# First attention: maximum taken off the raw scores before the transposition, one exponential per head from PSUM

**Profiler page.** How to read it: one execution, slowest core, us unless ns; L and a number is a source line. 1 busy time by engine, 2 the same in 40 slices (tenths; PEclk the granted TensorE clock), 3 DMA queues, 4 the chain that set the end, 5 groups by cost and what they waited for, 6 DMA issues and landing times. The chain is left out here.

```text
span 4871.6 us, 107747 instructions
## 1 busy us (share of the span) xinstructions
PE 4433.7 (91%) x33856; PEld 3022.9 (62%) x33856; DVE 3194.0 (66%) x11744; ACT 2663.3 (55%) x6717; POOL 876.1 (18%) x667
## 2 busy tenths in 40 slices
PE   5888887899988899999999998878999999999887
PEld 3666664577765566666666665436777777777643
DVE  7888885466655455544555444996666666666699
ACT  4998883222222455555555554226666666666522
POOL 2221222232222322222222222110000000000011
PEclk9999998899999899999999999999999999999999
DMA  5334331000000211111111111000000000000000
GB/s 98 38 36 37 36 35 16 7 1 0 0 3 7 25 15 18 19 19 19 15 18 19 19 19 21 0 1 19 1 1 1 1 1 1 1 1 1 8 18 17
DMA packets 137100, 74.56 MB, mean 15 GB/s; under 512 B 10897, under 2 KB 135217, under 8 KB 136369
## 3 DMA queue, kind: packets, MB, share of 16 engines
q1 hardware_dynamic: 136880, 72.44, 12.1%
HBM read 14.74 MB, written 4.19 MB: 4 GB/s over the span
## 5 line engine op out<-in xcount | busy, mean ns | idle before, releaser
L1920 ACT ACTIVATE r_prob<-banks,r_nmax 128x256 f32<-128x256 f32 x1026 | 451.4, 499 | 517.2 <-DVE r_nmax L2003 505.0
L2003 DVE TENSOR_REDUCE r_nmax<-banks 128x2 f32<-128x512 f32 x513 | 354.9, 692 | 569.0 <-PE banks L2124 567.2
L2119 PE MATMUL banks<-r_kt,r_spread 128*128 128x256 f32 x2056 | 671.4, 408 | 18.3 <-DMA r_stack<-r_parts 16.0
L709 ACT ACTIVATE c_prob<-c_sc,c_nmax 128x128 f32<-128x128 f32 (+1 forms) x1026 | 455.0, 450 | 89.7 <-DVE c_nmax L779 52.8
L779 DVE CUSTOM_DVE_ANT_0 c_sc<-banks,c_mask 128x128 f32<-128x128 f32 (+1 forms) x1028 | 322.4, 351 | 274.7 <-PE banks L874 267.1
L373 ACT ACTIVATE a_prob<-a_sc,a_nmax 128x256 f32<-128x256 f32 x1026 | 450.1, 505 | 48.8 <-DVE a_nmax L445 42.8
L445 DVE CUSTOM_DVE_ANT_0 a_sc<-banks,a_bias 128x256 f32<-128x256 f32 x1028 | 388.6, 418 | 106.3 <-PE banks L545 86.5
L874 PE MATMUL banks<-c_k,c_q 128*128 128x128 f32 (+1 forms) x2060 | 447.1, 340 | 0.2 <-DVE c_nmax L779 0.2
L2124 PEld LDWEIGHTS banks<-r_table,r_stack 128*32 128x32 bf16 x4112 | 215.8, 187 | 343.7 <-issue 343.7
L2124 PE MATMUL banks<-r_table,r_stack 128*32 128x256 bf16 x4112 | 413.2, 379 | 0.0
L2119 PEld LDWEIGHTS banks<-r_kt,r_spread 128*128 128x128 f32 x2056 | 310.3, 191 | 82.2 <-issue 17.9
(11 more groups left out here) (284 smaller groups left out, 8662.4 us busy)
## 6 DMA issues: line engine op xcount, KB each, us to landing
a_stack<-a_parts SPq DMA_DIRECT2D x408, 64.0 KB
r_stack<-r_parts SPq DMA_DIRECT2D x408, 64.0 KB
x_stream<-in_x SPq DMA_DIRECT2D x8, 512.0 KB, 7.2
a_bias<-in_a_bias SPq DMA_DIRECT2D x4, 1024.0 KB, 8.6
out<-x_stream SPq DMA_DIRECT2D x16, 256.0 KB, 2.3
g_w<-in_g_w SPq DMA_DIRECT2D x2, 512.0 KB
f_w<-in_f_w SPq DMA_DIRECT2D x4, 128.0 KB
g_w_in<-in_g_in SPq DMA_DIRECT2D x2, 256.0 KB
```

The source lines that it names most:

```text
L709: ins = nc.scalar.activation(prob[:, at, span], sc[:, at, span], ACT.Exp, bias=nmax[:, at, t:t + 1], scale=-1.0, accum_out=total[:, at, t: ...
L1920: ins = nc.scalar.activation(prob[:, s % 2, i, :], ps_s[:, s % 2, i * SEQ:(i + 1) * SEQ], ACT.Exp, bias=nmax[:, s % 2, i:i + 1], scale=-1.0)
L2003: nc.vector.tensor_reduce(nmax[:, s % 2, :], ps_s[:, s % 2].rearrange("p (i k) -> p i k", i=2), AX.X, ALU.min).then_inc(m_done, 1)
L2119: nc.tensor.matmul(ps_s[:, s % 2, i * SEQ:(i + 1) * SEQ], spread[:, u, q0:q0 + UQ].rearrange("p q h t -> p (q h t)"), kt[:, u, :], start=T ...
```

**Timings so far.**

| what | value |
|---|---|
| time, median of 3 runs | 4863.58 us (4860.6 to 4864.56) |
| the profiled execution: its time, its span | 4873.65 us, 4871.6 us |
| mean granted TensorE clock of that execution | 0.971 |
| first scores of stage 1 start, last ones start | 53.0 us, 751.2 us |
| busy from 100 to 500 us (of 400): PE, VectorE, ScalarE, GpSimd | 355.93, 355.09, 363.46, 85.23 us |
| DMA share from 100 to 500 us | 0.39 |

**Task.**

```python
x = x + _L0_attn_a_ref(_layernorm(x, axis=-1), ...)

def _L0_attn_a_ref(x, Wq, bq, Wk, bk, Wv, bv, rel_emb):
    ...
    q = heads(x @ Wq + bq)
    k = heads(x @ Wk + bk)
    v = heads(x @ Wv + bv)
    scores = jnp.einsum('bhid,bhjd->bhij', q, k) / jnp.sqrt(jnp.float32(dk))
    ...
    attn = jax.nn.softmax(scores + bias[None], axis=-1)
    out = jnp.einsum('bhij,bhjd->bhid', attn, v)
    return out.transpose(0, 2, 1, 3).reshape(B, L, D)
```

**Change tried.** The exponential moves behind the transposition. GpSimd now subtracts each row's minimum from the scores in place in sc, by a tensor_scalar with two operations (add 0, then subtract); for heads 5 and 13 ScalarE does that instead. PE transposes those differences, and ScalarE takes one 128 x 512 exponential per head from PSUM to pt. The buffer prob and the copies of pt on VectorE and ScalarE are gone. The first bf16 piece of query and key is now written by ScalarE from PSUM, where GpSimd wrote it; the wait for the transfers that read parts moves there with it. GpSimd's other three instructions of the split come one each after heads 10, 11 and 12. The wait for the scores before a stack is overwritten moves from GpSimd to the issuing queue.

```diff
 def stack_up(n, u):
     sp.wait_ge(parts_done, n + 1)
+    if later(n, 2):
+        sp.wait_ge(s_ready, NH * (n - 1))
...
 # GpSimd
-def split(n):
-    pool.wait_ge(qk_sb, n + 1)
-    if later(n):
-        pool.wait_ge(stacked, STACK * n)
-    step, settle, steps = chain(pool, pool_chain, n * 2)
-    hi, mid, lo = (parts[:, k] for k in range(3))
-    step(nc.gpsimd.tensor_tensor(hi, qk[:, :, :], zero[:, :].rearrange("p (a o) -> p a o", o=1).broadcast_to([P, 2, SEQ]), ALU.add))
-    settle()
-    nc.gpsimd.tensor_tensor(rest[:, :, :], qk[:, :, :], hi, ALU.subtract)
-    step(nc.gpsimd.tensor_tensor(mid, qk[:, :, :], hi, ALU.subtract))
-    settle()
-    if later(n, 2):
-        pool.wait_ge(s_ready, NH * (n - 1))
-    nc.gpsimd.tensor_tensor(lo, rest[:, :, :], mid, ALU.subtract).then_inc(parts_done, 1)
+hi, mid, lo = (parts[:, k] for k in range(3))
+
+def split(n, part):
+    if part == 0:
+        pool.wait_ge(qk_sb, n + 1)
+        nc.gpsimd.tensor_tensor(rest[:, :, :], qk[:, :, :], hi, ALU.subtract).then_inc(rest_done, 1)
+    elif part == 1:
+        nc.gpsimd.tensor_tensor(mid, qk[:, :, :], hi, ALU.subtract).then_inc(mid_done, 1)
+    else:
+        pool.wait_ge(rest_done, n + 1)
+        pool.wait_ge(mid_done, n + 1)
+        nc.gpsimd.tensor_tensor(lo, rest[:, :, :], mid, ALU.subtract).then_inc(parts_done, 1)
+
+def less_max(n, s):
+    at = s % DEPTH
+    pool.wait_ge(m_done, n * NH + s + 1)
+    pool.sem_inc(passed_pool, 1)
+    for qt in range(TPB):
+        ins = nc.gpsimd.tensor_scalar(sc[:, at, qt, :], sc[:, at, qt, :], 0.0, nmax[:, at, qt:qt + 1],
+                                      ALU.add, ALU.subtract)
+    ins.then_inc(less_done, 1)
+
+def batch(n, u):
+    for s in range(NH):
+        if s not in BY_ACT:
+            less_max(n, s)
+        if s in (10, 11, 12):
+            split(n + 2, s - 10)
...
 # ScalarE
 def copy_qk(n):
     act.wait_ge(qk_ps, n + 1)
     if later(n):
         act.wait_ge(parts_done, n)
+        act.wait_ge(stacked, STACK * n)
+    nc.scalar.activation(parts[:, 0, 0, :], ps_qk[:, 0:SEQ], ACT.Identity, bias=bqk[:, 0:1], scale=scale)
+    nc.scalar.activation(parts[:, 0, 1, :], ps_qk[:, SEQ:2 * SEQ], ACT.Identity, bias=bqk[:, 1:2])
     nc.scalar.activation(qk[:, 0, :], ps_qk[:, 0:SEQ], ACT.Identity, bias=bqk[:, 0:1], scale=scale)
     nc.scalar.activation(qk[:, 1, :], ps_qk[:, SEQ:2 * SEQ], ACT.Identity, bias=bqk[:, 1:2]).then_inc(qk_sb, 1)
+def less_max(n, s):
+    at = s % DEPTH
+    act.wait_ge(m_done, n * NH + s + 1)
+    for qt in range(TPB):
+        ins = nc.scalar.activation(sc[:, at, qt, :], sc[:, at, qt, :], ACT.Identity, bias=nmax[:, at, qt:qt + 1],
+                                   scale=-1.0)
+    ins.then_inc(less_act, 1)
 def exps(n, s):
-    h, at = n * NH + s, s % DEPTH
-    act.wait_ge(m_done, h + 1)
-    if s >= DEPTH or later(n):
-        act.wait_ge(t_done, h + 1 - DEPTH)
-    for qt in range(TPB):
-        ins = nc.scalar.activation(prob[:, at, qt, :], sc[:, at, qt, :], ACT.Exp,
-                                   bias=nmax[:, at, qt:qt + 1], scale=-1.0)
-    ins.then_inc(e_done, 1)
+    h, g = n * NH + s, s // GH
+    act.wait_ge(t_done, h + 1)
+    if s % GH == 0 and (g > 1 or later(n)):
+        act.wait_ge(av_done, n * NG + g - 1)
+    nc.scalar.activation(pt[:, g % 2, s % GH], ps_t[:, s % 2].rearrange("p (k q) -> p k q", k=TPB), ACT.Exp,
+                         scale=1.0 if s in BY_ACT else -1.0).then_inc(e_done, 1)
...
 def batch(n, u):
     for s in range(NH):
-        exps(n, s + 1) if s + 1 < NH else exps(n + 1, 0)
+        if s + 1 in BY_ACT:
+            less_max(n, s + 1)
+        exps(n, s)
...
 # VectorE: maxima waits for t_done instead of e_done, copy_pt is gone
...
 # PE
 def transpose_p(n, s):
-    pe.wait_ge(e_done, n * NH + s + 1)
+    if s in BY_ACT:
+        pe.wait_ge(less_act, n * len(BY_ACT) + BY_ACT.index(s) + 1)
+    else:
+        pe.wait_ge(less_done, n * (NH - len(BY_ACT)) + sum(x not in BY_ACT for x in range(s + 1)))
     if s >= 2 or later(n):
-        pe.wait_ge(co_done if s % 2 else ce_done, n * (NH // 2) + s // 2)
+        pe.wait_ge(e_done, n * NH + s - 1)
...
-                                      prob[:, s % DEPTH, qt, kt * P:(kt + 1) * P], c["ident"][:, :])
+                                      sc[:, s % DEPTH, qt, kt * P:(kt + 1) * P], c["ident"][:, :])
```

More of the change, by code:

```diff
@@ L261, in attention_bias_stage @@
     DEPTH = 4
+    BY_ACT = (5, 13)
     with nc.cleanup_on_exit(), ExitStack() as ctx:
@@ L265, in attention_bias_stage @@
         wq, wk, wv, bv = (sb(n, [P, D]) for n in ("wq", "wk", "wv", "bv"))
-        bqk, zero = sb("bqk", [P, 2]), sb("zero", [P, 2])
+        bqk = sb("bqk", [P, 2])
         bias = sb("bias", [P, NH, TPB, SEQ])
@@ L276, in attention_bias_stage @@
         nmax = sb("nmax", [P, DEPTH, TPB])
-        prob = sb("prob", [P, DEPTH, TPB, SEQ])
         pt = sb("pt", [P, 2, GH, TPB, SEQ])
@@ L285, in attention_bias_stage @@
         ps_f = c["psum"][:, 6:8]
-        passed = sem("passed")
+        passed, passed_pool = sem("passed"), sem("passed_pool")
         weights, bias_in, preset, cleared, bias_neg, bq_ready = (
             sem(n) for n in ("weights", "bias_in", "preset", "cleared", "bias_neg", "bq_ready"))
[L290 to L293, removed]
+        xh_done, xt_ps, xt_sb, qk_ps, v_ps, qk_sb, v_sb, rest_done, mid_done, parts_done, stacked, less_act = (
+            sem(n) for n in ("xh_done", "xt_ps", "xt_sb", "qk_ps", "v_ps", "qk_sb", "v_sb", "rest_done", "mid_done", "parts_done", "stacked", "less_act"))
+        s_ready, m_done, less_done, t_done, e_done, av_done, o_done, f_ps, f_done, dve_chain = (
+            sem(n) for n in ("s_ready", "m_done", "less_done", "t_done", "e_done", "av_done", "o_done", "f_ps", "f_done", "dve_chain"))
         STACK = 16 * 2 * NTERM
@@ L315, in _ @@
             stack_up(0, 0)
-            sp.wait_ge(preset, 4)
+            sp.wait_ge(preset, 3)
             stack_up(1, 1)
@@ L323, in _ @@
             nc.gpsimd.memset(va[:, :, :, :, :], 0.0).then_inc(preset, 1)
-            nc.gpsimd.memset(zero[:, :], 0.0).then_inc(preset, 1)
             nc.gpsimd.memset(stack[:, 1], 0.0).then_inc(preset, 1)
-            pool.wait_ge(preset, 3)
+            pool.wait_ge(preset, 2)
             nc.gpsimd.memset(va[:, :, :, :, DH:DH + 1], 1.0).then_inc(preset, 1)
-            def split(n):
-                pool.wait_ge(qk_sb, n + 1)
-                if later(n):
-                    pool.wait_ge(stacked, STACK * n)
-                step, settle, steps = chain(pool, pool_chain, n * 2)
-                hi, mid, lo = (parts[:, k] for k in range(3))
-                step(nc.gpsimd.tensor_tensor(hi, qk[:, :, :], zero[:, :].rearrange("p (a o) -> p a o", o=1).broadcast_to([P, 2, SEQ]), ALU.add))
-                settle()
-                nc.gpsimd.tensor_tensor(rest[:, :, :], qk[:, :, :], hi, ALU.subtract)
-                step(nc.gpsimd.tensor_tensor(mid, qk[:, :, :], hi, ALU.subtract))
-                settle()
-                if later(n, 2):
-                    pool.wait_ge(s_ready, NH * (n - 1))
-                nc.gpsimd.tensor_tensor(lo, rest[:, :, :], mid, ALU.subtract).then_inc(parts_done, 1)
@@ L344, in _ @@
-            split(0)
-            split(1)
-            each_pair(pool, c["batches"], lambda n, u: split(n + 2))
+            hi, mid, lo = (parts[:, k] for k in range(3))
[9 more added lines that the diff above has]
+                    nc.gpsimd.tensor_tensor(lo, rest[:, :, :], mid, ALU.subtract).then_inc(parts_done, 1)
@@ L348, in _ @@
+            for n in range(2):
+                for k in range(3):
+                    split(n, k)
+            each_pair(pool, c["batches"], batch)
         @block.scalar
@@ L363, in copy_qk @@
                     act.wait_ge(parts_done, n)
+                    act.wait_ge(stacked, STACK * n)
+                nc.scalar.activation(parts[:, 0, 0, :], ps_qk[:, 0:SEQ], ACT.Identity, bias=bqk[:, 0:1], scale=scale)
+                nc.scalar.activation(parts[:, 0, 1, :], ps_qk[:, SEQ:2 * SEQ], ACT.Identity, bias=bqk[:, 1:2])
                 nc.scalar.activation(qk[:, 0, :], ps_qk[:, 0:SEQ], ACT.Identity, bias=bqk[:, 0:1], scale=scale)
                 nc.scalar.activation(qk[:, 1, :], ps_qk[:, SEQ:2 * SEQ], ACT.Identity, bias=bqk[:, 1:2]).then_inc(qk_sb, 1)
-            def exps(n, s):
-                h, at = n * NH + s, s % DEPTH
-                act.wait_ge(m_done, h + 1)
-                if s >= DEPTH or later(n):
-                    act.wait_ge(t_done, h + 1 - DEPTH)
-                for qt in range(TPB):
-                    ins = nc.scalar.activation(prob[:, at, qt, :], sc[:, at, qt, :], ACT.Exp,
-                                               bias=nmax[:, at, qt:qt + 1], scale=-1.0)
-                ins.then_inc(e_done, 1)
[L377 to L380, removed]
+            def less_max(n, s):
[5 more added lines that the diff above has]
+                ins.then_inc(less_act, 1)
+            def exps(n, s):
```

(25 more changed lines are left out.)

**Estimate beforehand.** The loop through the single a_parts buffer and its transfers was taken to bound the first attention and to grow to 24.6 us: +3.0 us for 32 batches, +95 us, giving 4957 us, range 4905 to 5010; slower 0.86.

**Outcome.** Run time went up by 8.9%.

The changed kernel takes 5302.86 us (median of 4, 5297.94 to 5306.5) against 4864.07 us of the kernel before (median of 4); the ratio is 1.0895, with a 95% interval of 1.0876 to 1.0914. The profiled execution took 5306.29 us, its span is 5304.5 us.

The account below looks back on a forecast made before the run.

Parts of the forecast that it names:

- The limit before: First attention: one a_parts buffer, overwritten only after the stacking transfers read it; 16.9 us wait, loop about 21.6 us per batch.
- The price of the new GpSimd work: First attention, GpSimd: 28 x 0.482 us plus three splits at 1.16 us, an estimated 17.0 us per batch.
- The rest of the new work: ScalarE: one exponential pass from PSUM per head, priced like a 0.586 us copy; four passes writing the first piece, 1.83 us.
- The longer loop: One-buffer loop: work of 7.7 to 7.8 us instead of 4.7, plus 16.9 us transfers, 24.6 us per batch; +95 us.
- The way to a faster kernel: Wait partly removed by the change, engines at 19 us per batch set pace: 83 us gained, 4781 us; chance of faster 0.10.

**Why the prediction had the sign right and the size wrong.**

The change made the kernel 439 us slower (4864.07 to 5302.86 us). The main cause is the price of one GpSimd instruction, the tensor_scalar that adds 0 and subtracts the row's minimum: 1.158 us on 128x256 (1.126 from one start to the next), 28 times per batch, 31.5 us of a batch of 35.6 us in which GpSimd idles only 0.6 us. With the same subtraction written as (multiply by -1, add the minimum), and nothing else changed but the sign of the exponential's scale, the instruction took 0.483 us and the kernel 4948.75 us.

- **The limit before.** The prediction said that one buffer for the bf16 pieces bounds the kernel before: GpSimd may write it only after the transfers, 16.9 us of wait and 4.7 us of work, 21.6 us per batch. The trace before bears that out: from 100 us on GpSimd waited for nothing else before it wrote the buffer (523.2 us before 31 batches), and the batches came 21.6 us apart (78.89 to 748.49 us for 31). That a second buffer there would free the kernel was not tried.
- **The price of the new GpSimd work: the step that failed.** The prediction put it at "28 x 0.482 us" and found that "all of that would fit in some 19 us". It took the 0.482 us from a tensor_scalar of the same shape in another attention. That row was read rightly, but its operations are (add, multiply), and the new one has (add, subtract). Nine such instructions with different operations, put into GpSimd's idle time of the kernel before, show what this difference costs: 0.48 us for (add, multiply) and (multiply, add), 1.15 us for (add, subtract), (add, add) and (multiply, subtract); the two pairs tried both in place and into another buffer cost the same either way. The term was 13.5 us and measured 31.5; with the subtractions (3.4 us) and the idle time (0.6 us) as measured that makes 35.5 us per batch, 13.9 more than before, 445 us over 32 batches, against 439 measured. So GpSimd itself became the limit, which the prediction had ruled out at 17.0 us. The Trainium skill, GPSIMD Engine Reference, section 4.1 Engine selection, calls one-input elementwise work on GpSimd "roughly line-rate". The runs do not bear out one rate for all of it: 0.48 to 1.15 us on the same tile, by the operations.
- **The rest of the new work.** The exponential from PSUM was put at 0.586 us and took 0.598; the four passes by ScalarE were put at 1.83 us per batch and took 1.57 us in one batch of the trace (508.17 to 509.74 us, since they overlap a little). These were right to a few tenths of a microsecond.
- **The longer loop.** The prediction made the loop 24.6 us per batch, +95 us, 4957 us (4863.58 and 95 add up to 4959; the slip changes nothing). In the kernel as changed the loop never ended last after the start of the stage: the transfers were done long before ScalarE asked, and with a second buffer for the pieces the kernel took 5290.72 us, 12 us less. With the pair written as multiply and add the time was 4948.75 us, as if the loop had set it, but a second buffer on top of that left it at 4916.2 us, and the batch at 23.9 us instead of 24.2. The loop and whatever else sets the pace lie close together there, so the agreement of 4949 with 4957 is in good part chance.
- **The way to a faster kernel.** The prediction's other side was that the engines set a pace of 19 us per batch and 4781 us. With neither the dear pair nor the single buffer the kernel still took 4916.2 us, 57 us over the kernel before at its side, at 23.9 us per batch. So the claim that the work of the engines fits into 19 us fails too: PE alone was busy for 343 of the 400 us from 100 to 500 us, an estimated 20.5 us of such a batch, and the engines wait for each other besides. The waits point to the order of the work: each head now passes VectorE, GpSimd, PE and ScalarE one after the other, and the split's instructions sit between heads in GpSimd's order. That this chain costs the rest was not isolated; PE's granted clock of 0.91, against 0.99 before, may have a part in it.

**What to carry to other kernels.**

Take an instruction's duration from a row with the same engine, shape and operations, not from the same opcode alone; on GpSimd the pair of operations was worth a factor of 2.4. Where such a row is missing and the engine is to carry a share of the work that could fill it, put the doubtful term at its dear end into the sum too and see whether the engine would then be the limit. And where a time comes out as forecast, look whether the waits are there that the theory needs: here two limits lay within half a microsecond per batch of each other (24.2 us with the loop of the transfers, 23.9 without).

**What the runs showed of the hardware.**

GpSimd's tensor_scalar on 128x256 f32 takes 0.48 us for one multiply and one add in either order, 1.15 us for (add, subtract), (add, add) and (multiply, subtract), and 0.92 us for a single add or subtract of a per-partition scalar: two operations can cost half of one. A subtraction rewritten as multiply by -1 and add, with the sign put into the next instruction's scale, was 2.4 times as fast (0.483 us instead of 1.158).

GpSimd's work did not slow VectorE's reads from PSUM, but it did slow some of its work on SBUF. The groups by line, first of the kernel before (100 to 950 us), then of the changed one (100 to 1100 us); L195 is the normalisation, L445 and L457 are the maxima before and after:

```profile
L445 DVE CUSTOM_DVE_ANT_0 a_sc<-banks,a_bias 128x256 f32<-128x256 f32 x966 | 365.2, 418 | 78.6 <-PE banks L545 59.5 <-DVE moments L238 9.1 <-ACT a_prob L373 8.0
...
L195 DVE TENSOR_SCALAR a_xh<-x_stream,moments,rstd 128x128 f32 x60 | 18.0, 342 | 0.0
```
```profile
L457 DVE CUSTOM_DVE_ANT_0 a_sc<-banks,a_bias 128x256 f32<-128x256 f32 x896 | 341.3, 420 | 417.0 <-PE banks L547 411.6 <-issue 3.0
...
L195 DVE TENSOR_SCALAR a_xh<-x_stream,moments,rstd 128x128 f32 x56 | 24.4, 518 | 0.0
```

The normalisation from SBUF to SBUF grew from 342 to 518 ns, while the maxima, with one operand in PSUM, stayed at 418 and 420 ns. Not all work on SBUF grew: the statistics (L228) took 282 and 281 ns. That GpSimd is the cause is shown by the kernel before with the nine instructions added and nothing else changed, where the normalisation took 418 ns (100 to 950 us). The Trainium skill, SBUF — State Buffer, section Who interferes with whom, says that VectorE and GpSimd share a pair of ports under an exclusive lock, which VectorE takes in its 2-port modes (open to tensor_scalar) or with two SBUF inputs. The rows agree with it; which mode L195 runs in no row shows.

TensorE's granted clock fell in the changed kernel after PE had waited for GpSimd. In the windows view of one such place, the first stretch follows a wait of 3.2 us before the transposes, the second comes 5 us later:

```profile
513.30:515.60 2.30, 2.30 (x10) 1.84 (x10) 0.22 (x1) 1.17 (x3) 2.30 (x3) 0.50 0.00 0
...
520.50:522.30 1.80, 1.07 (x13) 0.76 (x9) 1.13 (x7) 0.87 (x2) 1.80 (x3) 1.00 0.64 58
```

The third figure from the end is the clock: 0.50 is 1.2 GHz, 1.00 is 2.4 GHz. Four transposes took 1.12 us in the first stretch and 0.60 in the second. It cost the changed kernel little: GpSimd, which set the pace, waited for the other engines for only 19.9 us of 1000.
